# Moving three quarters of a segment softmax's scans into the stage that feeds them

## The chip, the core and the metric

The kernel runs on one NeuronCore of a Trainium2 chip. The metric is the device time of one execution in microseconds (us), the median over several runs. The core has five instruction queues: PE (matrix products and transposes), DVE (the vector engine), ACT (the scalar engine), POOL (GpSimd, here the issuer of indirect transfers) and SP (the issuer of plain transfers). Each runs its own program in order, and they meet only at semaphores.

## The reference

Two graph layers run over 100,000 nodes of 128 features and 25,000 edges sorted by destination. The first is an attention layer with 4 heads of 16 channels, the second a weighted neighbour sum. Only the attention's softmax over the edges of one destination matters here:

```python
alpha = jnp.sum(q[dst] * k_e, axis=-1) / jnp.sqrt(jnp.float32(C))
alpha = _segment_softmax(alpha, dst, n)
msg = (v[src] + ee) * alpha[..., None]
out = jax.ops.segment_sum(msg, dst, num_segments=n).reshape(n, H * C)
x_r = xm @ W_skip + b_skip
beta = jax.nn.sigmoid(jnp.concatenate([out, x_r, out - x_r], axis=-1) @ W_beta)
out = beta * x_r + (1.0 - beta) * out
```

`_segment_softmax` takes the maximum of `alpha` over each run of equal destinations, the exponential of the difference, and divides by the sum over the run.

## The kernel before, in words

The edges lie as 128 partitions times T = 196 columns, each partition holding 196 consecutive edges. The nodes lie as 196 groups of 512. The program has these stages:

- **Stage A** (`step_a`, 196 steps and a few more for the pipeline's tail) does two things in one step. The *edge* part gathers the source and destination rows of 128 edges (POOL), transposes them (PE), forms keys, values and queries (PE) and stores per edge 64 values into `val` (ACT) and 4 logits into `alpha` (DVE). The *dense* part loads a group of 512 node rows twice (plain and transposed, SP), forms the layer's output for nodes without edges (PE), gates it, normalises it (ACT, DVE) and stores it to the table `h_tab` (ACT's queue). The gate is a chain over engines: PE's product `pd`, ACT's exponential `em` (L681, L683), DVE's `ep`, `beta` (L989, L998) and four products into `hpre` (L1005). At the head of a DVE step stands the small product `prod` (L985) for the edges of two steps ago; after it DVE waits for `em`.
- **The scans** (L1020 to L1089, nearly all on DVE) turn `alpha` and `val` into softmax sums over runs. A scan walks along the 196 columns of a partition; a run that crosses from one partition to the next is joined by transposing the partitions' totals (PE), scanning them and transposing back. In order: 4 running maxima over heads (L1024), the join of the maxima, the maxima corrected (L1037), logits and decays taken below the maximum (L1041 to L1043), their exponentials (ACT, L768 and L769), 4 running products of the decays (L1051), 4 running sums of the weights (L1054), the values multiplied by the weights (L1057), 64 running sums of the values (L1062), the join of the sums, and the correction of all sums (L1077 to L1083).
- **Stage B** (`b1_...` interleaved with `d2_...`) turns the sums back to rows, gates and normalises them, scatters them into `h_tab` (POOL) and begins the second layer.

While the scans run, SP copies 57 groups of `h_tab` to `h_two` (L358) and then loads the first groups of stage B from there (L355).

The lines that the prediction speaks of are L681 and L683 (`em`), L735 to L740 (ACT's copies of edge products), L721 (ACT's normalised rows), L985 to L1005 (DVE's step), L464 and L467 (gathers), and the scans above.

Of the kernel before, what the change touches and what calls it, by code (L numbers as in the profile page):

```python
# [23 lines left out]
FAR = 1e38  # L24
NZ = 3
# [43 lines left out]
def gnn_kernel(nc, x, xT, src, dst, ea, eaT, ew, w_n2mT, w_edgeT, w_q, b_q, w_k, b_k, w_v, b_v,  # L69
# [13 lines left out]
    UV = 12  # L83

# [11 lines left out]
    with ExitStack() as ctx:  # L96
# [22 lines left out]
        def scan_part(first, n):  # L119
            return scan_buf[:, H * first:H * (first + n)].rearrange("p (h t) -> p h t", h=H)  # L120
        rmax = scan_part(0, T + 1)
        decay = scan_part(T + 1, T)
        cdec = scan_part(2 * T + 1, T)
        rden = scan_part(3 * T + 1, T)
# [4 lines left out]
        ones_t = sb("ones_t", [P, T])  # L129
# [12 lines left out]
        o3 = sb("o3", [P, 2, 2 * DM])  # L142
        xg = sb("xg", [P, U, GN])
        hd_own = sb("hd_own", [P, 2 * D])
        oT_own = sb("oT_own", [P, P])
        oT = [ring_b[:, 0, :], ring_b[:, 1, :], oT_own[:, :]]
        hd2 = [ring_a[:, 0:2, :].rearrange("p a f -> p (a f)"), ring_a[:, 2:4, :].rearrange("p a f -> p (a f)"),
               ring_b[:, 2:4, :].rearrange("p a f -> p (a f)"), hd_own[:, :]]
# [25 lines left out]
        def mean_of(ju, i):  # L174
# [57 lines left out]
        carm = sb("carm", [P, H])  # L232
# [4 lines left out]
            "w_in", "fill_e", "pad_in", "ea_cp", "ea_cp2", "z_cp", "edge_in", "edge_in2", "padded", "id0", "id1", "fills", "gp_fill", "wprod", "wcopy",  # L237
# [6 lines left out]
            "sc", "sc_pe", "sc_act",  # L244
# [274 lines left out]
        def _(pe):  # L519
# [51 lines left out]
            pe.transpose(pt[:, 1, 0:H], cumT[0:H, 0:P], ident[0:H, 0:H]).then_inc(S["sc_pe"], 1)  # L571
# [117 lines left out]
        def _(act):  # L689
# [36 lines left out]

            def step_a(k, u, it):
                if live(k, 2, T):
# [37 lines left out]

            act.wait_ge(S["sc"], 3)
            act.activation(decay[:, :, :], decay[:, :, :], ACT.Exp).then_inc(S["sc_act"], 1)  # L768
            act.activation(alpha[:, :, :], alpha[:, :, :], ACT.Exp).then_inc(S["sc_act"], 1)  # L769
# [93 lines left out]
        def _(dve):  # L863
# [21 lines left out]
            dve.memset(ones3[:, :], 1.0)  # L885
            link(dve.memset(ones_t[:, :], 1.0))
# [73 lines left out]
            dve.tensor_copy(em[:, 0, 0:1], ones_t[:, 0:1]).then_inc(S["wcopy"], 1)  # L960
# [18 lines left out]

            def step_a(k, u, it):  # L980
# [39 lines left out]
            dve.wait_ge(S["v_a"], T)  # L1020
            dve.wait_ge(S["na_d1"], T)
            dve.wait_ge(S["al_a"], T)
            for h in range(H):
# [251 lines left out]
```

## Time and profile before

| | |
|---|---|
| median of three runs | 1750.45 us (1749.05 to 1753.67) |
| the profiled execution | 1754.77 us |
| its span, first to last instruction | 1753.2 us |
| busy in the span: DVE, PE, ACT, POOL | 76%, 71%, 70%, 60% |
| DMA, mean over the span | 212 GB/s |

The profile is of one execution. Its busy shares are averages over stages with different limits, so the rows below are taken stage by stage. A row of the timeline gives the start in us from the span's start, how long it took, engine, line, operation, what it writes and reads, shapes, the count of instructions merged into it, and in brackets how long the engine stood idle before it and what ended that. "issue" is idle time in which the engine waited for nothing that the profile shows; "remote" is a release whose source it does not know.

### The profile page before, as it was taken

How to read it: one execution, taken by the hardware profiler on the slowest of the kernel's cores; microseconds unless marked ns; L12 is line 12 of the kernel's file. 1: busy time of each engine (PE TensorE's matmuls, PEld its weight loads, DVE VectorE, ACT ScalarE, POOL GpSimd, SP SyncE). 2: the span in 40 equal slices, each digit the busy share in tenths (PEclk: the TensorE clock that was granted, in tenths of full speed). 3: DMA queues.
4: the chain of work that ended last, by engine and by line, in shares of the span. 5: the costliest groups of instructions: out<-in, count | busy, mean ns of one | idle time of the engine just before them, and what ended most of it. 6: DMA issues, size and time to landing. Idle time of an engine off the chain costs nothing.

```text
span 1753.2 us, 34395 instructions
## 1 busy us (share of the span) xinstructions
PE 1243.9 (71%) x9183; PEld 1097.5 (63%) x9183; DVE 1326.3 (76%) x4874; ACT 1230.6 (70%) x4223; POOL 1045.3 (60%) x1182
## 2 busy tenths in 40 slices
PE   0788888888888880067777777677888866675752
PEld 0677777777777770056667666566666655565642
DVE  2677777778777788977877778699999976464653
ACT  0699999999999992047877778799999962222221
POOL 0666666666666640025655555788888846666665
PEclk9999999999999995589999999899999988677785
DMA  4799999999999987414444444899999942232221
GB/s 139 250 307 306 304 306 304 303 303 307 306 305 307 306 287 253 148 53 141 157 148 143 148 141 139 277 285 287 287 286 290 294 141 86 74 93 76 77 81 39
DMA packets 210146, 371.98 MB, mean 212 GB/s; under 512 B 36740, under 2 KB 67821, under 8 KB 208935
## 3 DMA queue, kind: packets, MB, share of 16 engines
q1 hardware_dynamic: 120822, 200.48, 35.6%
q10 hardware_dynamic: 57771, 108.12, 16.7%
q0 software_dynamic: 31360, 61.17, 14.1%
q8 instruction: 77, 1.26, 0.3%
q14 instruction: 116, 0.95, 0.2%
HBM read 231.39 MB, written 161.37 MB: 224 GB/s over the span
## 4 chain that ended last, share of the span: by engine, by line
DVE 33%; ACT 31%; issue 12%; PE 11%; another core or an unknown queue 7%; DMA 3%; POOL 1%; DVEq 1%; SPq 1%; ACTq 0%; POOLq 0%
ACT scan_buf L721 9%; ACT hout L721 9%; DVE stats L966 7%; DVE hpre L1005 3%; DVE hpre L1147 3%; ACT big L740 3%; ACT scan_buf L800 2%; DVE hpre L1217 2%; ACT em L681 2%; PE pd L593 2%; DVE scan_buf L1111 2%; DVE val L1062 2%; PE pd L594 2%; DVE hout L976 1%
## 5 line engine op out<-in xcount | busy, mean ns | idle before, releaser
L966 DVE BATCH_NORM_STATS2 stats<-hpre 128x6 f32<-128x256 f32 x882 | 334.8, 421 | 1.8
L464 POOL DMA_INDIRECT ring_a<-in_x,gidx x196 | 185.6, 947 | 212.7 <-PE pt L554 139.1
L721 ACT ACTIVATE hout<-hpre,nb,rs 128x128 f32<-128x128 f32 x686 | 294.2, 484 | 3.1 <-DVE hout L976 1.7
L721 ACT ACTIVATE scan_buf<-hpre,nb,rs 128x128 f32<-128x128 f32 x686 | 293.7, 484 | 1.8 <-issue 0.8
L1005 DVE SCALAR_TENSOR_TENSOR hpre<-pd,beta,xg 128x128 f32<-128x128 f32 x784 | 220.8, 345 | 28.0
L563 PE MATMUL pd<-w_sx,scan_buf 128*128 128x129 f32 x1568 | 229.1, 275 | 0.0
L481 POOL DMA_INDIRECT h_tab<-ring_a,sidx x100 | 99.1, 991 | 206.2 <-ACT ring_a L792 181.7
L467 POOL DMA_INDIRECT ring_b<-in_x,gidx x196 | 185.7, 948 | 60.2 <-issue 60.2
L497 POOL DMA_INDIRECT big<-h_tab,gidx x196 | 193.8, 989 | 35.4 <-POOL big L503 29.8
L616 PEld LDWEIGHTS pk<-w_sb,scan_buf 128*128 128x128 f32 x1568 | 208.9, 194 | 6.9
L563 PEld LDWEIGHTS pd<-w_sx,scan_buf 128*128 128x128 f32 x1568 | 206.4, 191 | 2.6
L616 PE MATMUL pk<-w_sb,scan_buf 128*128 128x128 f32 x1568 | 207.8, 276 | 0.0
L560 PE MATMUL pd<-bias,ones 128*128 128x258 bf16 x392 | 107.7, 275 | 89.8 <-issue 72.8
L681 ACT ACTIVATE em<-pd,top_c 128x4 f32<-128x4 f32 (+1 forms) x294 | 78.4, 267 | 101.8 <-remote 46.0
L1217 DVE SCALAR_TENSOR_TENSOR hpre<-pair,pfar,pk 128x128 f32<-128x128 f32 x196 | 54.6, 341 | 119.3 <-remote 99.7
L512 POOL DMA_INDIRECT out_z<-hout,sidx x100 | 102.8, 1028 | 70.3 <-DVE hout L976 41.9
L552 PE MATMUL pt<-bias,ones 128*128 128x256 bf16 x784 | 118.5, 274 | 27.9 <-DMA r_o<-r_o 27.9
L858 ACT ACTIVATE scan_buf<-pd 128x512 f32<-128x512 f32 x49 | 29.0, 592 | 153.6 <-remote 116.0
L512 POOL DMA_INDIRECT out_z<-scan_buf,sidx x96 | 98.2, 1023 | 50.2 <-issue 26.5
L613 PE MATMUL pk<-bias,ones 128*128 128x512 bf16 x196 | 77.1, 393 | 64.3 <-ACT scan_buf L800 36.3
L989 DVE TENSOR_SCALAR ep<-em 128x4 f32<-128x4 f32 x196 | 42.9, 219 | 105.2 <-issue 101.4
L675 ACT ACTIVATE lv<-stats,eps_c 128x4 f32<-128x4 f32 x245 | 71.2, 291 | 72.8 <-DVE stats L966 70.1
(194 smaller groups left out, 3662.7 us busy)
## 6 DMA issues: line engine op xcount, KB each, us to landing
xg<-in_x SPq DMA_DIRECT2D x196, 256.0 KB
scan_buf<-in_xT SPq DMA_DIRECT2D x196, 256.0 KB
val<-h_tab SPq DMA_DIRECT2D x139, 256.0 KB
h_tab<-hout ACTq DMA_DIRECT2D x98, 256.0 KB
h_tab<-scan_buf ACTq DMA_DIRECT2D x98, 256.0 KB
out_z<-hout ACTq DMA_DIRECT2D x98, 256.0 KB
out_z<-scan_buf ACTq DMA_DIRECT2D x98, 256.0 KB
h_two<-h_tab SPq DMA_DIRECT2D x57, 256.0 KB, 9.5
```

Of the source, the lines that this page charges most:

```text
L464: gp.indirect_dma_start(out=ring_a[:, u, :], out_offset=None, in_=x[:, :], in_offset=bass.IndirectOffsetOnAxis(ap=gidx[:, k, 0:1], axis=0))\
L467: gp.indirect_dma_start(out=ring_b[:, u, :], out_offset=None, in_=x[:, :], in_offset=bass.IndirectOffsetOnAxis(ap=gidx[:, k, 1:2], axis=0))\
L497: gp.indirect_dma_start(out=agg[:, k, :], out_offset=None, in_=h_tab[:, :], in_offset=bass.IndirectOffsetOnAxis(ap=gidx[:, k, 0:1], axis=0))\
L512: gp.indirect_dma_start(out=out[:, :], out_offset=bass.IndirectOffsetOnAxis(ap=sidx[:, k:k + 1], axis=0), in_=hout[q % U][:, i * D:(i + 1) ...
L552: pe.matmul(pt[:, u % 2, 2 * P:4 * P], ones3[:, :], bias3[:, 0:2 * P], start=True, stop=True)
L560: pe.matmul(pd[:, u % 2, 2 * b:2 * b + 2, 0:D + 1], ones3[:, :], bias_x2, start=True, stop=False)
L563: mm = pe.matmul(pd[:, u % 2, j, 0:D + 1], xgT[:, u, j * P:(j + 1) * P], w_sx[:, 0:D + 1], start=False, stop=j % 2 == 1)
L616: mm = pe.matmul(pk[:, g % 2, i * D:(i + 1) * D], xgT[:, g % 2, i * P:(i + 1) * P], w1_sb[:, :], start=False, stop=i == NJ - 1)
L681: act.activation(e, logit, ACT.Relu, bias=top_c[:, 0:1], scale=sign).then_inc(cl_sem, 1)
L721: ins = act.activation(hout[ju][:, i * D:(i + 1) * D], hpre[:, ju, i * D:(i + 1) * D], ACT.Identity, bias=nb_of(ju, i), scale=rs_of(ju, i))
L966: ins = dve.bn_stats(stats[:, ju, i, :, :].rearrange("p j s -> p (j s)"), two)
L1005: ins = dve.scalar_tensor_tensor(out=hpre[:, u, i * D:(i + 1) * D], in0=pd[:, u % 2, i, 0:D], scalar=beta[:, u % 2, i:i + 1], in1=xg[:, u, ...
```

## The change

The 196 columns are cut into four chunks of TC = 49. The first three chunks are scanned inside stage A, each while the next chunk's edges arrive; the fourth is scanned after stage A. For this the running maxima are kept per partition, without the value carried in from the partition before: `mloc`, which replaces `rmax`. The carry is brought in afterwards, by the factors `fade` (for a partition's totals) and `cexp` (per column, in place of `cdec`), which are exponentials of differences of maxima.

Inside stage A a new function `scan_piece(k)` stands on DVE between `prod` and `ep`. In the 49 steps that follow a chunk it does: two steps with two maxima scans each, two steps with two subtractions each, one step with one addition (then ACT takes the exponentials, `chunk_exps`, at the head of its next step), eight steps with two products of 196 columns each, and 34 steps with two scans of 49 columns each. After stage A the same functions run over the last chunk, at full width.

```diff
+    TC = T // 4
+    SCANS = H + H * C
...
+        cexp = scan_part(0, T)
+        own = sb("own", [P, 5 * D])
+        mloc = [own[:, 0:2 * (T + 1)].rearrange("p (h t) -> p h t", h=2), sb("mloc_b", [P, 2, T + 1])[:, :, :]]
+        decay = own[:, 2 * (T + 1):2 * (T + 1) + H * TC].rearrange("p (h t) -> p h t", h=H)
...
+            def chunk_exps(c):
+                cols = slice(c * TC, (c + 1) * TC)
+                act.wait_ge(S["log_a"], c + 1)
+                act.activation(decay, decay, ACT.Exp)
+                act.activation(alpha[:, :, cols], alpha[:, :, cols], ACT.Exp).then_inc(S["sc_act"], 1)
+
             def step_a(k, u, it):
+                c = k // TC - 1
+                if 0 <= c < 3 and k % TC == 2 + 5:
+                    chunk_exps(c)
...
+            def local_max(c, h):
+                m = mloc[h // 2]
+                return dve.tensor_tensor_scan(m[:, h % 2, 1 + c * TC:1 + (c + 1) * TC], far[:, c * TC:(c + 1) * TC],
+                                              alpha[:, h, c * TC:(c + 1) * TC],
+                                              m[:, h % 2, c * TC:c * TC + 1] if c else -FAR, ALU.add, ALU.max)
...
+            def run_scan(c, i):
+                a, b = c * TC, (c + 1) * TC
+                h = i if i < H else (i - H) // C
+                row = alpha[:, h, :] if i < H else val[:, h, (i - H) % C, :]
+                return dve.tensor_tensor_scan(row[:, a:b], decay[:, h, :], row[:, a:b],
+                                              row[:, a - 1:a] if c else 0.0, ALU.mult, ALU.add)
+
+            def scan_piece(k):
+                c, s = (k - 2) // TC - 1, (k - 2) % TC
+                if c < 0:
+                    return
+                if s < 2:
+                    dve.wait_ge(S["al_a"], (c + 1) * TC)
+                    last_piece()
+                    local_max(c, 2 * s)
+                    piece_done(local_max(c, 2 * s + 1))
+                elif s < 4:
+                    last_piece()
+                    piece_done(below_max(c, s - 2))
+                elif s == 4:
+                    last_piece()
+                    cut_runs(c).then_inc(S["log_a"], 1)
+                elif 7 <= s < 15:
+                    dve.wait_ge(S["sc_act"], c + 1)
+                    dve.wait_ge(S["v_a"], (c + 1) * TC)
+                    weigh(c, 2 * (s - 7), 4)
+                    piece_done(weigh(c, 2 * (s - 7) + 1, 4))
+                elif s >= 15:
+                    last_piece()
+                    run_scan(c, 2 * (s - 15))
+                    piece_done(run_scan(c, 2 * (s - 15) + 1))
+
             def step_a(k, u, it):
                 if live(k, 2, T):
...
                     dve.scalar_tensor_tensor(out=prod[:, ju % 2, :], in0=pk[:, ju % 2, 0:DM], scalar=QSCALE,
                                              in1=q_sb[:, ju % 2, :], op0=ALU.mult, op1=ALU.mult).then_inc(S["pr_a"], 1)
+                scan_piece(k)
                 if live(k, 0, T):
                     wait(dve, S["em_d1"], k + 1)
...
-            for h in range(H):
-                dve.tensor_tensor_scan(cdec[:, h, :], decay[:, h, :], ones_t[:, :], 1.0, ALU.mult, ALU.mult)
-            dve.wait_ge(S["sc_act"], 2)
+            dve.wait_ge(S["v_a"], T)
+            dve.wait_ge(S["sc_act"], 4)
             for h in range(H):
-                dve.tensor_tensor_scan(rden[:, h, :], decay[:, h, :], alpha[:, h, :], 0.0, ALU.mult, ALU.add)
+                weigh(3, h, 1)
...
+            for i in range(SCANS):
+                ins = run_scan(3, i)
             link(ins)
```

On DVE, in a step of stage A, there stood before (`prod` is the head of the step, `ep` the first instruction that needs `em`):

```order
L985 SCALAR_TENSOR_TENSOR prod<-pk,q_sb 128x64
L989 TENSOR_SCALAR ep<-em 128x4
L994 TENSOR_REDUCE alpha<-prod 128x4
L998 RECIPROCAL beta<-ep 128x4
L1005 SCALAR_TENSOR_TENSOR hpre<-pd,beta,xg 128x128 x4
L971 SCALAR_TENSOR_TENSOR nb<-stats,rs 128x4
```

and there stands now, in one of the 34 steps of a chunk that scan values (`own` holds the decays; a scan is listed under the name SCALAR_TENSOR_TENSOR):

```order
L1065 SCALAR_TENSOR_TENSOR prod<-pk,q_sb 128x64
L1032 SCALAR_TENSOR_TENSOR val<-own,val 128x49 x2
L1070 TENSOR_SCALAR ep<-em 128x4
L1075 TENSOR_REDUCE alpha<-prod 128x4
L1079 RECIPROCAL beta<-ep 128x4
L1086 SCALAR_TENSOR_TENSOR hpre<-pd,beta,xg 128x128 x4
L985 SCALAR_TENSOR_TENSOR nb<-stats,rs 128x4
```

Two scans of 49 columns have moved in front of the gate; the rest of the step is as it was.

After stage A, DVE had this before (from the last subtraction to the first copy for the join of the sums):

```order
L1043 TENSOR_TENSOR scan_buf<-scan_buf,far 128x784
L1051 SCALAR_TENSOR_TENSOR scan_buf<-scan_buf,ones_t 128x196 x4
L1054 SCALAR_TENSOR_TENSOR scan_buf<-scan_buf,alpha 128x196 x4
L1057 TENSOR_TENSOR val<-val,alpha 128x3136 x4
L1062 SCALAR_TENSOR_TENSOR val<-scan_buf,val 128x196 x64
L1064 COPY hpre<-val 128x64
```

and has this now (from the last chunk's addition to the first product for the join):

```order
L1018 TENSOR_TENSOR own<-own,far 128x196
L1113 MEMSET hpre 4x1
L1115 COPY hpre<-pt 4x128
L1116 SCALAR_TENSOR_TENSOR hpre<-hpre,pt 4x128
L1025 TENSOR_TENSOR val<-val,alpha 128x16x49 x4
L1124 COPY carm<-pt 128x8
L1126 TENSOR_SCALAR scan_buf<-own,carm 128x196 x2
L1126 TENSOR_SCALAR scan_buf<-mloc_b,carm 128x196 x2
L1134 TENSOR_TENSOR scan_buf<-pfar,scan_buf 128x784
L1032 SCALAR_TENSOR_TENSOR alpha<-own,alpha 128x49 x4
L1032 SCALAR_TENSOR_TENSOR val<-own,val 128x49 x64
L1141 TENSOR_TENSOR hpre<-val,fade 128x64
```

The multiplications and the 68 scans that stay there work on 49 columns instead of 196, and the correction factors (L1126, L1134) are new.

## Rows read from the trace of the kernel before

**Rows 1.** The page: busy tenths of DVE and ACT in 40 slices of the span.
```profile
DVE  2677777778777788977877778699999976464653
ACT  0699999999999992047877778799999962222221
```
**Rows 2.** Groups by line, 100 to 600 us: busy us, mean ns, idle before.
```profile
L464 POOL DMA_INDIRECT ring_a<-in_x,gidx x161 | 152.2, 945 | 146.1 <-PE pt L554 118.5 <-issue 24.4 <-remote 3.1
...
L681 ACT ACTIVATE em<-pd,top_c 128x4 f32<-128x4 f32 x161 | 44.0, 273 | 21.0 <-remote 19.3 <-PE pd L563 1.6
...
L989 DVE TENSOR_SCALAR ep<-em 128x4 f32<-128x4 f32 x161 | 35.6, 221 | 77.3 <-issue 76.7 <-ACT em L683 0.7
```
**Rows 3.** Busy us in a window (PE, PEld, DVE, ACT, POOL), PEclk, DMA share, GB/s.
```profile
300.00:400.00 100.00, 85.21 (x711) 76.98 (x710) 79.37 (x356) 94.64 (x355) 60.73 (x66) 1.00 0.95 304
```
**Rows 4.** Timeline of DVE, two steps in the middle of stage A.
```profile
302.23 0.21 DVE L985 SCALAR_TENSOR_TENSOR prod<-pk,q_sb 128x64 f32<-128x64 f32 x1
303.10 0.17 DVE L989 TENSOR_SCALAR ep<-em 128x4 f32<-128x4 f32 x1 [0.65 <-issue]
...
305.46 0.20 DVE L985 SCALAR_TENSOR_TENSOR prod<-pk,q_sb 128x64 f32<-128x64 f32 x1
306.01 0.28 DVE L989 TENSOR_SCALAR ep<-em 128x4 f32<-128x4 f32 x1 [0.34 <-issue]
```
**Rows 5.** Timeline of DVE, two early steps with no wait.
```profile
58.74 0.21 DVE L985 SCALAR_TENSOR_TENSOR prod<-pk,q_sb 128x64 f32<-128x64 f32 x1
...
61.23 0.20 DVE L985 SCALAR_TENSOR_TENSOR prod<-pk,q_sb 128x64 f32<-128x64 f32 x1
```
**Rows 6.** Timeline of DVE, from the end of stage A to stage B.
```profile
666.93 1.94 DVE L1024 TENSOR_TENSOR_SCAN scan_buf<-far,alpha 128x196 f32<-128x196 f32 x4 [2.59 <-ACT scan_buf L721]
...
670.14 0.41 DVE L1031 TENSOR_TENSOR_SCAN hpre<-hpre,pt 4x128 f32<-4x128 f32 x1
...
671.17 1.42 DVE L1037 SCALAR_TENSOR_TENSOR scan_buf<-pfar,carm,scan_buf 128x196 f32<-128x196 f32 x4
672.63 0.98 DVE L1041 TENSOR_TENSOR alpha<-alpha,scan_buf 128x784 f32<-128x784 f32 x1
...
680.11 13.41 DVE L1057 TENSOR_TENSOR val<-val,alpha 128x3136 f32<-128x3136 f32 x4
693.55 29.36 DVE L1062 TENSOR_TENSOR_SCAN val<-scan_buf,val 128x196 f32<-128x196 f32 x64
722.95 0.22 DVE L1064 COPY hpre<-val 128x64 f32<-128x64 f32 x1
...
753.41 0.57 DVE L1089 TENSOR_TENSOR_SCAN pfar<-same,ones_t 128x196 f32<-128x196 f32 x1
753.89 0.58 DVE L1094 TENSOR_TENSOR o<-val,alpha 128x128 f32<-128x128 f32 x2
```
**Rows 7.** Timeline of ACT in the same stretch: the exponentials.
```profile
675.53 0.86 ACT L768 ACTIVATE scan_buf<-scan_buf 128x784 f32<-128x784 f32 x1 [8.69 <-DVE scan_buf L1043]
676.30 0.84 ACT L769 ACTIVATE alpha<-alpha 128x784 f32<-128x784 f32 x1
```
**Rows 8.** Timelines of SP and PE: copies, first loads, first use.
```profile
669.63 36.80 SPq L358 DMA_DIRECT2D h_two<-h_tab  x57
720.63 1.76 SPq L355 DMA_DIRECT2D xg<-h_two  x4
...
758.82 1.06 PE L606 MATMUL pt<-ident,xg 128*128 128x128 f32 x4
```
**Rows 9.** Timelines of DVE and POOL: a two-input product beside scatters.
```profile
755.85 0.39 DVE L1094 TENSOR_TENSOR o<-val,alpha 128x128 f32<-128x128 f32 x1 [0.58 <-PE pt L584]
...
780.98 0.39 DVE L1094 TENSOR_TENSOR o<-val,alpha 128x128 f32<-128x128 f32 x1
...
779.79 0.97 POOL L481 DMA_INDIRECT h_tab<-hd_own,sidx  x1 [3.36 <-ACT hd_own L792]
781.07 1.07 POOL L481 DMA_INDIRECT h_tab<-hd_own,sidx  x1 [0.30 <-issue]
```

More of the change, by code:

```diff
@@ L884, in _ @@
             dve.memset(pair[:, :, :], 1.0)
-            dve.memset(ones3[:, :], 1.0)
-            link(dve.memset(ones_t[:, :], 1.0))
+            for m in mloc:
+                dve.memset(m[:, :, 0:1], -FAR)
+            link(dve.memset(ones3[:, :], 1.0))
             dve.wait_ge(S["edge_in"], 7 * 16)
@@ L978, in normalise, with piece_done, last_piece @@
                 return ins
+            pieces = [0]
+            def piece_done(ins):
+                pieces[0] += 1
+                ins.then_inc(S["piece_a"], 1)
+            def last_piece():
+                wait(dve, S["piece_a"], pieces[0])
+            def local_max(c, h):
[3 more added lines that the diff above has]
+                                              m[:, h % 2, c * TC:c * TC + 1] if c else -FAR, ALU.add, ALU.max)
@@ L1032, in _ @@
                 .then_inc(S["sc"], 1)
+            dve.wait_ge(S["v_a"], T)
+            dve.wait_ge(S["sc_act"], 4)
+            for h in range(H):
+                weigh(3, h, 1)
+            dve.wait_ge(S["mm_d1"], G)
             dve.wait_ge(S["sc_pe"], 2)
-            dve.tensor_copy(carm[:, :], pt[:, 1, 0:H])
-            link(dve.tensor_copy(rmax[:, :, 0], pt[:, 1, 0:H]))
+            link(dve.tensor_copy(carm[:, :], pt[:, 1, 0:2 * H]))
             for h in range(H):
-                ins = dve.scalar_tensor_tensor(out=rmax[:, h, 1:T + 1], in0=pfar[:, :], scalar=carm[:, h:h + 1],
-                                               in1=rmax[:, h, 1:T + 1], op0=ALU.add, op1=ALU.max)
@@ L1039, in _ @@
-            link(ins)
-            dve.tensor_tensor(alpha[:, :, :], alpha[:, :, :], rmax[:, :, 1:T + 1], ALU.subtract)
-            link(dve.tensor_tensor(decay[:, :, :], rmax[:, :, 0:T], rmax[:, :, 1:T + 1], ALU.subtract))
-            dve.tensor_tensor(decay[:, :, :], decay[:, :, :],
-                              far[:, :].rearrange("p (a t) -> p a t", a=1).to_broadcast([P, H, T]), ALU.add)\
-                .then_inc(S["sc"], 1)
-            dve.wait_ge(S["sc_act"], 1)
-            for q in range(U):
-                dve.wait_ge(ring["h_st"][q], last)
@@ L1068, in _ @@
-            dve.tensor_copy(sum_b[:, DM:DM + H], cdec[:, :, T - 1]).then_inc(S["sc"], 1)
+                dve.tensor_scalar(cexp[:, h, :], mloc[h // 2][:, h % 2, 1:T + 1], carm[:, h:h + 1], -LEAD,
+                                  ALU.subtract, ALU.max)
+            dve.scalar_tensor_tensor(out=fade[:, H:2 * H], in0=carm[:, 0:H], scalar=pfar[:, T - 1:T],
+                                     in1=carm[:, H:2 * H], op0=ALU.add, op1=ALU.subtract)
+            for i in range(2):
+                ins = dve.tensor_tensor(fade[:, 2 * i:2 * i + 2], mloc[i][:, :, T], carm[:, H + 2 * i:H + 2 * i + 2],
+                                        ALU.subtract)
@@ L1073, in _ @@
                                    ALU.mult, ALU.add).then_inc(S["sc"], 1)
+            for q in range(U):
+                dve.wait_ge(ring["h_st"][q], last)
             dve.wait_ge(S["sc_pe"], 4)
```

93 lines of the change are left out of this document (53 added, 40 removed).

## The prediction

> **What bounds the kernel now.** I began with the page, which says where each engine is busy. In slices 3 to 15 DVE shows 7 or 8 tenths and ACT 9: stage A. In slices 16 and 17 ACT shows 2 and then 0 while DVE shows 8 and 9: the scans, with everybody waiting for one engine [rows 1]. A change there is worth its full time only if nothing else needs that stretch, and the work has to go into a stage that has room, so I read both.
>
> Stage A by windows: ACT is busy 94.64 of 100 us, DVE 79.37, DMA 95% [rows 3]. By groups, 500 us hold 161 steps, so a step takes 3.106 us. ACT's only long wait is 21.0 us ahead of `em`; DVE waits 77.3 us ahead of `ep`, 0.48 us a step [rows 2]. So ACT sets the pace, held up now and then by a product that comes late. The timeline shows DVE's room where the change puts its work: between the end of `prod` and `ep` lie 0.65 us in one step and 0.34 in the next [rows 4]. Early in the stage, where DVE waits for nothing, a step takes it 61.23 - 58.74 = 2.49 us [rows 5]. DVE therefore has between 0.34 and 0.65 us to give per step, in the mean about 0.5 (0.48 of waiting; 3.106 - 2.49 = 0.62 if its own handovers close up too).
>
> The stretch after stage A: DVE starts the maxima at 666.93, when ACT's last rows are done, and reaches the copies for the join of the sums at 722.95 [rows 6]. That is 56.0 us, of which 29.4 are the 64 value scans and 13.4 the multiplications. Beside it SP's copies start at 669.63 and are done before the load at 720.63, so 51.0 us are taken there too [rows 8]: this is the second line to the end, and the first thing to look at when the first gets shorter.
>
> **The change, part by part.** The sum is made against the profiled execution's 1754.77 us (its span of 1753.2 and 1.6 around it), 4.3 over the median of 1750.45; I take the difference over to the median.
>
> *Removed:* the 56.0 us from 666.93 to 722.95.
>
> *Added in the same stretch.* First the price of a 49-column scan, which no row shows. Back to back a 196-column one takes 29.36 / 64 = 0.459 us; alone it takes 0.57, and one of 128 columns 0.41 [rows 6]. From below: in proportion, 0.459 / 4 = 0.115. From above: 0.41, the shortest scan shown. The line through the two lone ones, 0.57 - 147 x 0.16 / 68, gives 0.22 at 49, and back to back it must be somewhat less. I take 0.20, nearest to that line, since the scans of later chunks also read their start value from memory.
> - Maxima: 4 x 0.20 and three small copies, 1.1.
> - Subtractions and the addition: five operations of 98 to 196 columns. A product of 3136 columns takes 13.41 / 4 = 3.35, that is 1.07 ns a column, and 784 columns alone take 0.98, so some 0.14 on top [rows 6]. 4 x 0.17 + 0.27 and two handovers: 1.0.
> - Join of the maxima: its transposes run beside the subtractions; its scan of 0.41 [rows 6] and one copy stay, 0.8.
> - Exponentials of the last chunk on ACT: 784 columns take 0.86 and follow at 0.77 [rows 7]; 196 take at least 0.2. Two start when the addition is done and end about when the join's scan does: 0.2 of waiting.
> - Multiplications on a quarter: 13.41 / 4 = 3.4.
> - Correction factors: four of 196 columns at no more than 1.42 / 4 [rows 6], one of 784 at 0.98, four small ones, 2.9. Their exponentials on ACT lie beside the scans that follow and cost nothing; without that cover they would cost the 0.86 of a full-width one.
> - 68 scans: 68 x 0.20 = 13.6 (68 x 0.115 = 7.8 to 68 x 0.41 = 27.9).
> - Drains and handovers 0.3.
>
> Sum 23.3. From the join of the sums on, both kernels have the same operations. The stretch shrinks by 56.0 - 23.3 = 32.7 us.
>
> The Trainium skill bears on the scan's price. "VectorE: DVE Perf Modes" (section on the TRN2 errata) gives a vector instruction a fixed 58 cycles at 0.96 GHz whatever its size, so that cutting one into four pays it four times; "DVE: opcode table, instruction layouts, handler registers and perf-mode slots" (section 6) lets a scan run at half an element per cycle. That makes (58 + 392) / 0.96 = 0.469 us for 196 columns, which the trace's 0.459 agrees with, and (58 + 98) / 0.96 = 0.163 for 49, which no row here shows. By it the 68 scans are 11.1 and the stretch 20.8 us.
>
> *Added in stage A, on DVE.* In the 34 scanning steps of a chunk 2 x 0.20 = 0.40 us, ahead of `ep`. The need is 2.49 + 0.40 = 2.89 against a step of 3.106. In the longer kind of step the 0.65 hides it wholly, in the shorter kind it stands over by some 0.1. In the 8 multiplying steps 2 x 0.27 = 0.54 (196 columns at 1.07 ns and part of the 0.14): 3.03 against 3.106. What waits behind a late `ep` is `beta`, the four products into `hpre`, and by those PE's next `pd`, SP's next loads, which stand behind a wait for them, and ACT's normalisation. ACT's busy time and its waits ahead of `em` make 94.64 + 100 x 21.0 / 500 = 98.8 of 100 us [rows 2, 3], so it hardly ever waits for DVE's products: they lie ready, and 0.1 should not reach it. I put 0 on the path, and up to 0.1 x 147 = 14.7 if every step of the three chunks passes it on.
>
> *Added in stage A, on ACT.* Three times two exponentials of 196 columns at the head of a step: between 0.19 (a quarter of 0.77) and 0.86 each, 0.29 taken, 1.7 us in all. ACT has no room (94.64 of 100), so this counts. Its waits cover nothing for sure: ACT's new wait for the addition is for work that DVE did a step before, and DVE's wait for the exponentials comes two steps later. Queued behind ACT's wait would be its edge copies and `em`. With small overruns I take 2 us for stage A (0 to 12).
>
> *The copies.* They start from the last store of stage A and keep their 51.0 us. The first product of stage B that needs a loaded group starts 758.82 - 753.89 = 4.9 us after stage B's first DVE work [rows 6, 8]. In the new kernel that work starts at 753.89 - 32.7 = 721.2, so the group is needed at 726.1, 5.5 us after the load is issued. At the 304 GB/s of stage A [rows 3] all four loads of 256 KB take 3.5 us, so at least 2 us are left. A stretch that shrank by more than about 35 us would wait here.
>
> Total: 1754.77 - 32.7 + 2 = 1724.1 for the profiled execution, and 1720 for the median.
>
> **Rivals.**
> 1. *Cheap scans, and the copies take over.* At 0.115 to 0.16 a scan the stretch would shrink by 35 to 38, and the copies stop it at 35: 1715. The wait would show ahead of PE's first transposes of `xg`. For it: proportion. Against it: two lone scans whose line does not go through zero.
> 2. *DVE paces the chunk steps.* If the handovers take more than in the early steps, each of the 147 steps grows by 0.1: 1720 + 15 = 1735. For it: DVE would be at over 90% in a loop where it and ACT alternate. Against it: the 2.49 contain all handovers.
> 3. *Scans as dear as the shortest shown.* At 0.41 the stretch keeps 14.3 more, and the 102 scanning steps need 2.49 + 0.82 = 3.31, 0.2 too much, 20.8: 1755, no change. Against it: that scan reads its input from PSUM and stood alone.
> 4. *DVE waits for GpSimd, slower.* The new instructions read two operands from SBUF, and POOL is at its gathers 60.73 of 100 us, 0.945 each [rows 2, 3]. If such an instruction had to wait for a running gather to end, the mean rest would be 0.945 / 2, times 0.61 for the chance of meeting one: 0.29 each, 0.58 for a pair. The need is then 2.49 + 0.40 + 0.58 = 3.47, 0.36 over, and 147 steps make 53 us: 1773. It decides from 32.7 / 147 = 0.22 us a step. Against it: the two-input product of stage B takes 0.39 us beside no scatter and 0.39 on top of one, and it is the scatter that gets longer, 1.07 against 0.97 [rows 9]. So the price falls on POOL, which waits 118.5 us for PE anyhow [rows 2]. The Trainium skill, "SBUF — State Buffer" (section "Who interferes with whom"), says that a vector instruction with two SBUF inputs and a GpSimd one that reads SBUF block each other in full, whichever starts first holding the port. By that rule this rival would hold; the trace shows only POOL's side of it, and only 0.10 us of the 0.30 that overlap.
>
> **How the numbers follow.** The forecast has 0.72, rival 1 0.10, rival 2 0.10, rival 3 0.03, rival 4 0.05. A measurement of this kernel can tell 0.3%, about 5 us, from no change. Forecast and rivals 1 and 2 are faster (0.92), rival 3 is the same (0.03), rival 4 slower (0.05). The forecast's own range is 1714 to 1730 (scans at 0.16 to 0.26, stage A 0 to 6). Down to rival 1 and up to rival 2 the range is 1711 to 1737; it leaves rivals 3 and 4 out.
>
> **What would show it.** In the profile of the changed kernel: scans of 49 columns that follow each other every 0.20 us (68 in 13.6 us after stage A); 23 us from the first maxima to the first product for the join; stage A's last ACT rows within 2 us of where they are now, at about 669; in a chunk's steps an `ep` whose wait has shrunk from 0.34 to 0.65 towards nothing, with ACT at 94% or more; the first `xg` transposes of stage B without a wait. I am wrong if stage A ends later than 680, if a scan takes over 0.3, or if PE waits there for SP's loads.

## The result, and the profile after

The changed kernel took 1716.82 us (median of ten runs, 1711.01 to 1723.65), the kernel before 1744.67 us (also ten): a ratio of 0.9842 with a 95% interval of 0.9814 to 0.9869. In a second set of runs it was 1715.81 against 1746.18, a ratio of 0.9829 (0.9800 to 0.9858). So the change takes off 28 to 30 us, 1.6 to 1.7%; forecast were 30.4 us (1750.45 to 1720).

The page of the changed kernel, tenths of busy time in 40 slices, as in [rows 1]:

```profile
DVE  2777899989998998877877786899999975464553
ACT  0899999999999994177877786899999952222220
```

DVE now shows 8 and 9 tenths where it showed 7 and 8 (slices 5 to 16), and the two slices in which ACT shows 2 and 0 tenths beside DVE's scans now show 4 and 1. The timeline of DVE from the first maxima after stage A to stage B's first product, the counterpart of [rows 6] (start us, duration us, engine, line, operation, operands, shapes, count, idle before):

```profile
658.37 0.53 DVE L1006 TENSOR_TENSOR_SCAN own<-far,own,alpha 128x49 f32<-128x49 f32 x2 [2.24 <-ACT scan_buf L724]
...
661.50 3.63 DVE L1025 TENSOR_TENSOR val<-val,alpha 128x784 f32<-128x784 f32 x4
...
667.47 0.95 DVE L1032 TENSOR_TENSOR_SCAN alpha<-own,alpha 128x49 f32<-128x49 f32 x4
668.33 13.62 DVE L1032 TENSOR_TENSOR_SCAN val<-own,val 128x49 f32<-128x49 f32 x64
681.98 0.26 DVE L1141 TENSOR_TENSOR hpre<-val,fade 128x64 f32<-128x64 f32 x1
...
713.07 0.58 DVE L1173 TENSOR_TENSOR own<-val,alpha 128x128 f32<-128x128 f32 x2
```

From the first maxima to the join of the sums 681.98 - 658.37 = 23.6 us pass, where there were 56.0. From the first maxima to stage B it is 54.7 us, where there were 753.89 - 666.93 = 87.0: 32.3 us less. The 64 value scans of the last chunk take 13.62 / 64 = 0.213 us each.

SP's copies and first loads, and PE's first use of a loaded group, as in [rows 8]:

```profile
661.11 36.74 SPq L360 DMA_DIRECT2D h_two<-h_tab  x57
712.24 1.76 SPq L357 DMA_DIRECT2D xg<-h_two  x4
...
717.99 1.06 PE L609 MATMUL pt<-ident,xg 128*128 128x128 f32 x4
```

From the start of the copies to the first load 51.1 us pass, as before, and PE's transposes of `xg` have no bracket: they do not wait. But the load is now issued 0.8 us ahead of stage B's first work (713.07), where it was 33 us ahead.

Stage A itself, by groups from 100 to 600 us and in the window of 300 to 400 us, as in [rows 2, 3]:

```profile
L466 POOL DMA_INDIRECT ring_a<-in_x,gidx x161 | 153.4, 953 | 147.0 <-PE pt L556 117.9 <-issue 22.0 <-remote 7.2
...
L684 ACT ACTIVATE em<-pd,top_c 128x4 f32<-128x4 f32 x160 | 43.8, 274 | 20.3 <-remote 17.0 <-PE pd L565 2.8
...
L1070 DVE TENSOR_SCALAR ep<-em 128x4 f32<-128x4 f32 x161 | 33.8, 210 | 32.3 <-issue 30.1 <-ACT em L686 0.9
```
```profile
300.00:400.00 100.00, 85.56 (x711) 77.02 (x708) 90.03 (x413) 94.65 (x356) 61.01 (x65) 1.00 0.95 305
```

DVE's busy time rises from 79.37 to 90.03 us in 100, its wait ahead of `ep` falls from 77.3 to 32.3 us, and everything else reads as before: 161 steps in 500 us, the same share of ACT, of the transfers and of POOL, the same wait ahead of `em`. Two steps of DVE in the second chunk, as in [rows 4]:

```profile
420.16 0.20 DVE L1065 SCALAR_TENSOR_TENSOR prod<-pk,q_sb 128x64 f32<-128x64 f32 x1
420.29 0.52 DVE L1032 TENSOR_TENSOR_SCAN val<-own,val 128x49 f32<-128x49 f32 x2
420.72 0.28 DVE L1070 TENSOR_SCALAR ep<-em 128x4 f32<-128x4 f32 x1
...
423.20 0.21 DVE L1065 SCALAR_TENSOR_TENSOR prod<-pk,q_sb 128x64 f32<-128x64 f32 x1
423.32 0.53 DVE L1032 TENSOR_TENSOR_SCAN val<-own,val 128x49 f32<-128x49 f32 x2
424.08 0.17 DVE L1070 TENSOR_SCALAR ep<-em 128x4 f32<-128x4 f32 x1 [0.23 <-issue]
```

The two scans fill the shorter kind of step, and of the longer kind 0.23 us of waiting are left.

Where the 42 us between the two profiled executions are (1754.77 to 1712.82): 32.3 in the stretch, and 10.9 at the head, which the change does not touch. There DVE waits for one small transfer, in the kernel before until 34.88 us, in the changed one until 20.94:

```profile
34.88 0.28 DVE L900 TENSOR_REDUCE val<-val 1x1 int32<-1x128 f32 x1 [16.94 <-DMA val<-val]
```
```profile
20.94 0.27 DVE L914 TENSOR_REDUCE val<-val 1x1 int32<-1x128 f32 x1 [3.21 <-DMA val<-val]
```

That is scatter between executions: in the experiments the same wait comes out long or short with no relation to the edit (stage A's first `em` starts between 41 and 54 us). Two profiles must therefore be compared by stage and not by their ends. The rest is stage A, 608.3 instead of 606.1 us from its first to its 196th `em`, and about 1 us less in stages B and C.

### The profile page after: what moved, and what is told of

The parts are those of the page before. It is cut to its first block, busy times and chain, and to the rows that moved or that the text cites. A ratio compares the mean times of both kernels' runs of the same rounds, so it can differ in the third digit from the quotient of the medians.

```text
span 1711.2 us, 34719 instructions
## 1 busy us (share of the span) xinstructions
PE 1244.4 (73%) x9184; PEld 1097.7 (64%) x9184; DVE 1346.8 (79%) x5156; ACT 1231.0 (72%) x4231; POOL 1044.0 (61%) x1182
## 4 chain that ended last, share of the span: by engine, by line
ACT 39%; DVE 26%; issue 11%; PE 11%; another core or an unknown queue 7%; DMA 2%; POOL 1%; SPq 1%; DVEq 0%; ACTq 0%; POOLq 0%
ACT hout L724 11%; ACT scan_buf L724 11%; DVE stats L980 4%; ACT scan_buf L813 4%; DVE hpre L1086 3%; ACT big L752 3%; ACT em L684 2%; DVE hpre L1296 2%; PE pd L596 2%; PE pk L619 2%; PE pd L597 2%; DVE hpre L1226 2%; DVE hout L990 2%; ACT lv L765 2%
## 5 line engine op out<-in xcount | busy, mean ns | idle before, releaser
L469 POOL DMA_INDIRECT ring_b<-in_x,gidx x196 | 185.4, 946 | 60.2 <-issue 60.2
L678 ACT ACTIVATE lv<-stats,eps_c 128x4 f32<-128x4 f32 x245 | 71.3, 291 | 77.3 <-DVE stats L980 71.3
L562 PEld LDWEIGHTS pd<-bias,ones 128*128 128x128 bf16 x392 | 38.3, 98 | 131.7 <-issue 122.1
```

The lines of the kernel that those rows point to most:

```text
L469: gp.indirect_dma_start(out=ring_b[:, u, :], out_offset=None, in_=x[:, :], in_offset=bass.IndirectOffsetOnAxis(ap=gidx[:, k, 1:2], axis=0))\
L562: pe.matmul(pd[:, u % 2, 2 * b:2 * b + 2, 0:D + 1], ones3[:, :], bias_x2, start=True, stop=False)
```

## The experiments

The runs were made on several chips, whose pace in stage A differs by up to 2%. Every kernel has steps 16 to 51 of stage A without any piece, so the length of steps 51 to 195, over that of steps 16 to 51, compares the kernels of different chips. Both are read from ACT's second instruction for `em`.

| kernel | steps 16 to 51, us | steps 51 to 195, us | ratio |
|---|---|---|---|
| before | 108.5 | 446.7 | 4.116 |
| changed | 108.7 | 448.1 | 4.124 |
| changed, again | 109.1 | 448.2 | 4.108 |
| changed, the last 64 value scans left out | 108.9 | 448.6 | 4.119 |
| changed, with SP's edit alone (see the last version) | 110.5 | 455.1 | 4.118 |
| no pieces | 110.1 | 453.2 | 4.116 |
| all four chunks after stage A | 110.1 | 453.3 | 4.117 |
| pieces, but no exponentials | 111.6 | 455.3 | 4.080 |
| four scans a step | 110.0 | 469.4 | 4.268 |
| one copy more on ACT | 108.9 | 450.1 | 4.134 |
| two products more on PE | 110.1 | 457.1 | 4.151 |
| half the plain load | 110.7 | 456.1 | 4.119 |

### The cut without the move

```diff
-                if c < 0:
-                    return
+                return
...
+            for c in range(3):
+                for h in range(H):
+                    ins = local_max(c, h)
+                link(ins)
...
+                for i in range(SCANS):
+                    ins = run_scan(c, i)
+                link(ins)
```

> The changed kernel with all four chunks after stage A, one after the other, by the same instructions: the cut and the maxima per partition stay, the move into stage A is undone. Theory (the cut by itself costs, the move pays): each chunk adds some 1.0 for maxima, 1.0 for differences, 1.3 of waiting for the exponentials, 3.6 of products and 68 x 0.22 = 15 of scans, 22 us in all; the stretch after stage A is 23.6 + 3 x 22 = 90 us against 56.0 before the change, stage A falls back to 606, and the time is 1717 + 64 = about 1781, 2% slower than before the change. Rival (the work itself became cheaper through the maxima per partition, and that is where part of the 32 us came from): the stretch is below 56 + 10, and the time within 0.5% of before.

Measured: 1809.28 us against 1772.15 on that chip. The ratio with its interval, 1.0165 (1.0101 to 1.0230), is not the quotient of these two medians, which is 1.021 and lies within that interval. Timeline of DVE after stage A:

```profile
675.92 0.41 DVE L1005 TENSOR_TENSOR_SCAN own<-far,alpha 128x49 f32<-128x49 f32 x2 [2.51 <-ACT scan_buf L724]
...
682.83 9.71 DVE L1031 TENSOR_TENSOR_SCAN val<-own,val 128x49 f32<-128x49 f32 x64
...
699.96 13.61 DVE L1031 TENSOR_TENSOR_SCAN val<-own,val 128x49 f32<-128x49 f32 x64
...
734.65 0.53 DVE L1005 TENSOR_TENSOR_SCAN own<-far,own,alpha 128x49 f32<-128x49 f32 x2
...
758.19 0.26 DVE L1152 TENSOR_TENSOR hpre<-val,fade 128x64 f32<-128x64 f32 x1
```

The stretch is 758.19 - 675.92 = 82.3 us against 56.0 before the change: the cut alone costs 26 us, and the gain is the move of 734.65 - 675.92 = 58.7 us out of it. I expected 90. In the times the interval of the ratio stands for 18 to 41 us over the kernel before, so the 26 lie within it. The first chunk is cheaper than the others, and the two rows of 64 say why: its scans start from a constant and take 9.71 / 64 = 0.152 us each, while the scans of a later chunk start from a value in memory, one per partition, and take 0.213. The operation, the shapes and the tiles are the same. A start value read from memory costs 0.061 us; the last version below shows it once more, with both kinds side by side.

### No pieces, and pieces without the exponentials

```diff
-                if c < 0:
-                    return
+                return
...
-                if 0 <= c < 3 and k % TC == 2 + 5:
-                    chunk_exps(c)
```

> The changed kernel without its pieces in stage A: DVE does none of the 147 steps' scans, differences and products, and ACT none of the six exponentials there, so three quarters of the softmax are left out; the last chunk is done as before. Measured by stage A from its first to its 196th `em`: 606.1 us in the kernel before, 608.3 in the changed one. My theory (the pieces lie in DVE's waits, and what they cost is small): the stage takes 606 to 606.5, and the stretch after it still about 23.6. If the pieces cost more than the comparison with the kernel before shows (say, because something else in the changed kernel made stage A shorter by several us), the stage falls well below 605. If they cost nothing and the 2 us are scatter between executions, it stays at 608.

The second kernel keeps DVE's pieces and leaves out only the last two lines of that diff (and takes comparisons in two places of DVE's work).

> The changed kernel with all of DVE's pieces in stage A, and without ACT's six exponentials there (weights and decays of the first three chunks are 0 or 1 from a comparison that takes the place of a subtraction or an addition, one for one, so DVE's work is the same). Stage A from its first to its 196th `em`, 608.3 in the changed kernel. Theory 1, the 2 us are ACT's: six exponentials of 0.36 us take 2.2 on the engine that sets the pace, so the stage falls to about 606.1. Theory 2, they are DVE's late `ep`: the stage stays at 608.3, and ACT waits longer ahead of `em` in the chunks' steps than in the kernel before.

Measured: 4.116 without any piece and 4.080 without the exponentials, 4.124 and 4.108 with everything, 4.116 before. One hundredth is 1.1 us. The first two runs of the changed kernel are 1.7 us apart, and two more kernels with the same stage A, 4.119 and 4.118, lie between them. The exponentials show little where they stand: the step that holds them and the next add up to 18.9 us over the three chunks (18.8 in the second run), where six steps of that stage take 18.7 in the mean and the same six of the kernel before took 18.2. So they cost 0.1 to 0.7 us, of the 1.6 that they take from start to start (in the first chunk 217.36 - 216.83 = 0.53 us in the timeline of ACT, times three). Neither theory of the second kernel on the 2 us of stage A was right, and of the first kernel's readings the last holds: the 2 us are the scatter of one execution, and all the pieces together cost 0, give or take 2 us. (The second kernel's low ratio comes from its slow steps 16 to 51, which no edit touches.)

### Four scans a step

```diff
                     last_piece()
+                    for spare in (oT[2][:, 78:78 + TC], carn[:, 0:TC]):
+                        dve.tensor_tensor_scan(spare, far[:, c * TC:(c + 1) * TC], far[:, c * TC:(c + 1) * TC],
+                                               top_c[:, 0:1], ALU.min, ALU.min)
                     run_scan(c, 2 * (s - 15))
```

> The changed kernel with four scans instead of two in each of the 102 scanning steps of stage A; the two added ones read a constant row and write to memory that nothing reads, so the result is the same. Two scans took 0.52 us together in stage A. Theory 1 (DVE's need was 2.49 + 0.52 = 3.01 of a step's 3.106 and the room is now used up): four make 2.49 + 1.04 = 3.53, 0.42 too much, and stage A grows by 30 to 43 us, with DVE's wait ahead of `ep` gone in those steps and ACT waiting ahead of `em` for it. Theory 2 (DVE set the pace of the chunk steps already with two): all of 102 x 0.52 = 53 us. Theory 3 (half a step is still free, and the profile's wait ahead of `ep`, 0.20 us a step in the mean, is only what the pieces' order leaves): under 10 us.

Measured: steps 51 to 195 take 469.4 us, on the same chip 453.2 without pieces: 16 us. They are 0.8 in the first chunk's 49 steps, 8.5 in the second's, 7.0 in the third's. One step of DVE in the second, and ACT's groups from 420 to 500 us (busy us, mean ns, idle before):

```profile
421.43 0.20 DVE L1068 SCALAR_TENSOR_TENSOR prod<-pk,q_sb 128x64 f32<-128x64 f32 x1
421.55 0.31 DVE L1058 TENSOR_TENSOR_SCAN own<-far,top_c 128x49 f32<-128x49 f32 x1
...
421.99 0.50 DVE L1032 TENSOR_TENSOR_SCAN val<-own,val 128x49 f32<-128x49 f32 x2
422.41 0.14 DVE L1073 TENSOR_SCALAR ep<-em 128x4 f32<-128x4 f32 x1
```
```profile
L724 ACT ACTIVATE hout<-hpre,nb,rs 128x128 f32<-128x128 f32 x48 | 20.9, 482 | 3.8 <-DVE nb L985 2.3 <-issue 1.5
L724 ACT ACTIVATE scan_buf<-hpre,nb,rs 128x128 f32<-128x128 f32 x46 | 20.0, 483 | 5.3 <-DVE nb L985 5.3
```

Theory 1 holds in kind, at half its size: I had priced a scan by its duration, 0.26, and in a row they cost only 0.215 each (422.41 - 421.55 = 0.86 for four). The need is 2.49 + 0.86 = 3.35 us against 154.6 / 49 = 3.155 on this chip, 0.2 too much in 34 steps, 6.6 us a chunk. With two scans the need is 2.92, and DVE has 0.2 us left. In the first chunk, where two of the four start from a constant, the need is about 0.1 less, and nearly all is hidden. When DVE is late, ACT waits for it ahead of its normalised rows (`nb`), not ahead of `em`.

### How far the copies let the stretch shrink

```diff
-            for i in range(SCANS):
+            for i in range(H):
                 ins = run_scan(3, i)
```

> The changed kernel without the 64 value scans of the last chunk, which are left out. It makes the stretch after stage A 13.6 us shorter. Theory (SP's copies are the second line, and with them stage B's loads, which are issued 51 us after the copies begin): DVE's first product for stage B comes 13.6 us earlier, about 49 us behind the 196th `em`, but PE waits some 8 to 11 us for the loaded groups ahead of its first `xg` transposes, and the first `relu` of the second layer comes only 2 to 4 us earlier, measured from the 196th `em` (75.0 us in the changed kernel, so 71 to 73). Rival (the loads have much slack, and 35 us was no cap): no wait ahead of those transposes and all of 13.6 us gained, 61.4 us.

Measured, in the timelines of DVE, SP and PE:

```profile
699.85 0.57 DVE L1173 TENSOR_TENSOR own<-val,alpha 128x128 f32<-128x128 f32 x2
...
711.68 1.76 SPq L357 DMA_DIRECT2D xg<-h_two  x4
...
714.25 1.12 PE L609 MATMUL pt<-ident,xg 128*128 128x128 f32 x4 [9.28 <-DMA xg<-h_two]
```

Stage B's first product comes 49.3 us behind the 196th `em`, 13.3 earlier than in the changed kernel on the same chip (62.6). But PE waits 9.28 us for the loads, and the second layer's first `relu` comes 72.62 us behind that `em` against 74.85: of 13.3 us, 2.2 arrive. The second line to the end is where the prediction put it.

### What sets the pace of stage A

The forecast took ACT for the engine without room. Three kernels put that to the test.

```diff
+                if TC + 2 <= k < T:
+                    act.activation(carn[:, 0:DM], far[:, 0:DM], ACT.Copy)
```

> The changed kernel with one more instruction of ACT in each of the 145 steps in which pieces are scanned: a copy of 64 columns into memory that nothing reads; the result is the same. It takes some 0.15 to 0.25 us. Theory 1 (ACT sets the pace of stage A and has no room, on which I costed its six exponentials in full): stage A grows by 145 x 0.2 = 22 to 36 us. Theory 2 (something else holds the step, the transfers that are 95% busy for instance, and ACT has some room in a step that its busy share hides): under 10 us, and then the six exponentials cost nothing either.

Measured: steps 51 to 195 take 450.1 us, 2 more than in the changed kernel on the same chip. ACT's groups from 100 to 600 us, and its window of 300 to 400 us:

```profile
L684 ACT ACTIVATE em<-pd,top_c 128x4 f32<-128x4 f32 x160 | 43.5, 272 | 14.9 <-remote 8.6 <-PE pd L565 4.1
...
L741 ACT ACTIVATE carn<-far 128x64 f32<-128x64 f32 x128 | 32.8, 256 | 0.2 <-issue 0.2
```
```profile
300.00:400.00 100.00, 85.36 (x709) 76.96 (x709) 89.92 (x415) 97.35 (x389) 60.23 (x65) 1.00 0.93 304
```

ACT took on 145 copies of 0.256 us, 37 us by their durations, and the steps grew by 2 us (by the ratios 1 to 3), about what two runs of one kernel differ by. Its busy share went from 94.65 to 97.35 only, at least in part because the durations of its instructions overlap, as the timeline shows:

```profile
301.63 0.26 ACT L741 ACTIVATE carn<-far 128x64 f32<-128x64 f32 x1
301.80 0.27 ACT L749 ACTIVATE val<-pk 128x64 f32<-128x64 f32 x1
```

The copy ends at 301.89, 0.09 us behind the start of the next instruction. From its start to that start are 0.17 us; at that distance the 145 copies take up 25 us and not 37. A share of 94.6% was not "no room". The Trainium skill, "ScalarE: Activation LUTs" (section "What ACT_TABLE_LOAD costs"), says that instructions of this engine that follow each other overlap by about 93 ns; these two overlap by 0.09 us, which agrees.

The second kernel moves fewer bytes:

```diff
-                    sp.dma_start(xg[:, u, :], rows_of(x, k)).then_inc(ring["xg_in"][u], 16)
+                    n = GN if k < TC else GN // 2
+                    sp.dma_start(xg[:, u, 0:n], rows_of(x, k)[:, 0:n]).then_inc(ring["xg_in"][u], 16)
```

> The changed kernel with only half of each plain group of node rows loaded from step 49 of stage A on, 128 KB of 256 (the other half keeps older rows, so the dense part of those groups is left out in half). A step moves 304 GB/s x 3.106 us = 944 KB. Theory 1 (the transfers set the pace of stage A, as an ACT that took on 37 us of copies without lengthening the stage suggests): without 14% of the bytes the step gets shorter, until DVE with its two scans is the bound (2.49 + 0.43 = 2.92 in a scanning step), so stage A loses 10 to 27 us in its 147 steps, and DVE's wait ahead of `ep` goes to nothing. Theory 2 (the chain over ACT and PE sets it, as I predicted): the stage keeps its length within 3 us, and DMA's share falls to some 0.82.

```profile
300.00:400.00 100.00, 83.72 (x697) 75.52 (x696) 88.15 (x405) 92.74 (x348) 59.12 (x64) 1.00 0.85 257
```

The transfers fall to 85% and 257 GB/s, and the stage keeps its length (4.119): theory 2, as far as the transfers go. The third puts more on PE:

```diff
-                    for w in range(4):
+                    for w in range(4 if k < TC + 2 else 6):
                         pe.matmul(pt[:, u % 2, 2 * P:4 * P], ones3[:, :], bias3[:, 0:2 * P], start=True, stop=True)
```

> The changed kernel with six instead of four of PE's products of a constant (256 columns, overwritten at once) in each step of stage A from step 51 on; steps 16 to 51 are as before and serve as the measure of this chip. Two of them add 0.22 us of PE's time to a step; the result is the same. Neither 37 us more on ACT nor 14% fewer bytes moved stage A, and PE shows 0.47 us of waiting a step ahead of its product `pd`. Theory 1 (PE is the pace: what it does in a step and the chain from its `pd` over ACT and DVE back to it follow each other, so its waiting is no room): steps 51 to 195 grow by 145 x 0.22 = 32 us, at least by 20. Theory 2 (the waiting is room): they grow by less than 5 us.

PE's group for `pd` from 200 to 600 us, in this kernel and in the changed one:

```profile
L562 PE MATMUL pd<-bias,ones 128*128 128x258 bf16 x252 | 69.2, 275 | 34.6 <-issue 32.3 <-DVE hpre L1086 1.1 <-DMA scan_buf<-in_xT 0.2
```
```profile
L562 PE MATMUL pd<-bias,ones 128*128 128x258 bf16 x256 | 70.1, 274 | 60.2 <-issue 51.8 <-DVE hpre L1086 6.8 <-DMA scan_buf<-in_xT 1.5
```

PE's wait gave way, from 60.2 to 34.6 us, and the steps grew by 3 to 5 us where 32 were added (4.151 against 4.108 to 4.124). So ACT, PE, the bytes of a transfer and DVE each have room in a step, and no one of them is the pace alone. The edits were made one at a time, and which chain of handovers makes the step 3.1 us long stays open.

### A version after these results

The changed kernel once more, on the chip on which the version with three edits was then timed:

> The changed kernel once more, unedited, on the chip on which the next runs are made, as the measure for them and for the result. On another chip it was 0.9842 of the time before. Theory: again 0.98 to 0.988 of the kernel before on this chip, with 49 steps of stage A (first to 196th `em`) within 2 us of a kernel without pieces and the first product for stage B about 62.5 us behind the 196th `em`.

Measured: 0.9829, and the first product for stage B 62.6 us behind the 196th `em`, as expected. The three edits together:

```diff
-    TC = T // 4
+    CB = (0, 54, 106, 157, T)
+    TC = 54
...
+            def carry(c):
+                return dve.tensor_tensor(carried, val[:, :, :, CB[c] - 1],
+                                         decay[:, :, 0:1].to_broadcast([P, H, C]), ALU.mult)
+            def fold(c):
+                a = CB[c]
+                return dve.tensor_tensor(val[:, :, :, a], val[:, :, :, a], carried, ALU.add)
...
-                                              row[:, a - 1:a] if c else 0.0, ALU.mult, ALU.add)
+                                              row[:, a - 1:a] if c and i < H else 0.0, ALU.mult, ALU.add)
...
+            for g in range(U):
+                load_h(g)
-            for g in range(GC):
+            for g in range(U, GC):
                 sp.dma_start(rows_of(h_two, g), rows_of(h_tab, g)).then_inc(S["h_cp"], 16)
```

> A version after what the runs showed, three edits on the changed kernel with the whole computation: chunks of 54, 52, 51 and 39 columns instead of 49 each, so that less is left for after stage A; the value carried in from the chunk before is added to the first column by two small operations, so that the 64 value scans start from a constant (0.15 us instead of 0.21 at 49 columns); and the first four groups of stage B are loaded ahead of the copies, so that the copies stop nothing before the scatters. Theory: the last chunk's value scans take 64 x 0.13 = 8.3 instead of 13.6, its products 0.75 less, the two added operations 0.7: the stretch is 5.5 us shorter, stage A is as long as before or 1 us shorter, and the time is 5 to 6 us (0.3%) under the changed kernel on the same chip. Rival (the steps with three scans, in the third chunk, pass stage A's end on): stage A grows by as much, and the time is the same.

Measured: 1706.97 us (1703.03 to 1712.34) against 1746.18 before and 1715.81 of the changed kernel on that chip; over the kernel before 0.9783 (0.9754 to 0.9811). Against the changed kernel the means of five runs each differ by 8.3 us, and a 95% interval worked out from those ten times reaches from 3.4 to 13.3. DVE, SP and PE:

```profile
668.69 0.87 DVE L1047 TENSOR_TENSOR_SCAN alpha<-own,alpha 128x39 f32<-128x39 f32 x4
669.48 8.37 DVE L1047 TENSOR_TENSOR_SCAN val<-own,val 128x39 f32<-128x39 f32 x64
...
708.97 0.58 DVE L1201 TENSOR_TENSOR own<-val,alpha 128x128 f32<-128x128 f32 x2
...
662.82 1.75 SPq L358 DMA_DIRECT2D xg<-h_tab  x4
664.62 34.88 SPq L365 DMA_DIRECT2D h_two<-h_tab  x53
...
713.89 1.06 PE L612 MATMUL pt<-ident,xg 128*128 128x128 f32 x4
```

64 scans of 39 columns take 8.37 us (0.131 each). The four scans of the weights just before them, as wide but still with a start value from memory, take 669.48 - 668.69 = 0.79 us up to the start of the first value scan, 0.198 each: 0.067 more. The first product for stage B comes 57.0 us behind the 196th `em`, 5.65 earlier, and the third chunk's three scans a step cost nothing: steps 51 to 195 take 448.5 us, in the changed kernel on that chip 448.2. The expected 5.5 us are there; the rest of the 8.3 is within the interval. Two of the edits apart:

> The version of three edits without the one on SP: chunks of 54, 52, 51 and 39 columns and the carried value added ahead of the value scans, with the copies ahead of stage B's loads as in the changed kernel. The stretch was 5.65 us shorter with these two edits. Theory (the loads of stage B then come late): PE waits some 3 us ahead of its first `xg` transposes, and of the 5.65 us 2 to 3.5 are gained, so the time is 3 to 6 us over that of the version with all three. Rival (the copies' place costs nothing): the time of the two versions is the same.

> The changed kernel with the edit on SP alone: the first four groups of stage B are loaded ahead of the copies and not copied (53 copies instead of 57). In the changed kernel PE does not wait for them. Theory: nothing to gain, since the loads were in time: within 2 us of the changed kernel on this chip. Rival (loads and copies that end earlier leave the transfers free for stage B's start): 3 us or more under it.

With the chunks and the carried value alone the ratio to before is 0.9820 (0.9794 to 0.9845), with SP's edit alone 0.9834 (0.9801 to 0.9867). Those two ran on one chip, 3.8 us apart in the median, with overlapping intervals. PE's wait in the first of them is there, but smaller than the 3 us I expected:

```profile
722.19 0.66 PE L610 MATMUL pt<-ident,xg 128*128 128x128 f32 x4 [0.93 <-DMA xg<-h_two]
```

The changed kernel was not timed on that chip. Its ratios on the others, 0.9842 and 0.9829, lie on both sides of the 0.9834, so SP's edit alone gains nothing that shows. Beside the other two edits it takes away that wait, about 1 us in the profile. Whether it is worth more in the time is not settled: the versions with and without it, 0.9783 and 0.9820, were timed on different chips, and their intervals overlap.

## Why the prediction was right, and where it was not

- **The stretch.** 23.3 us forecast, 23.6 measured, 32.7 to be saved and 32.3 saved. The scan was taken at 0.20 and took 0.213, which adds 0.9; the multiplications were 3.6 instead of 3.4; the small parts were a little cheaper. The choice of 0.20 went by the line through two lone scans, 0.22 at 49 columns, "and back to back somewhat less". What decided was the half-sentence after it: the start value from memory, 0.061 us of the 0.213, to which I gave no price. Both lone scans of that line start from a constant (1.0 in L1089, -FAR in L1031), and back to back such a scan takes 0.152 at 49 columns. So 0.20 was too dear for the scan that the line describes, by nearly as much as the start value then cost: that it came so near is in part luck. Of the Trainium skill's rule ("VectorE: DVE Perf Modes", section on the TRN2 errata, with "DVE: opcode table, instruction layouts, handler registers and perf-mode slots", section 6) I had worked out an estimate of 0.163. Scans that start from a constant take 0.152 at 49 columns and 0.131 at 39, so the rule's estimates (0.163 and 0.142) agree with them to 0.011 us; it does not hold for those that start from memory.
- **Stage A, DVE.** The two scans lie in DVE's wait, as forecast: the wait fell from 77.3 to 32.3 us and the stage kept its length. The doubled scans showed the end of that room, at a need of about 3.1 to 3.2 us.
- **Stage A, ACT: the step that failed.** "ACT sets the pace", "ACT has no room (94.64 of 100), so this counts", and the 1.7 us of exponentials that make the 2 us of stage A. The exponentials cost 0.1 to 0.7 us, and ACT took 37 us of copies (25 from start to start) while the steps grew by 1 to 3. The total of +2 agreed with the one profile by chance; what remains is 0, give or take 2. The mistake was to add up busy share and waits of an engine to 98.8% and to conclude that it had no room: the shown durations overlap, and a wait can close up. On the sum it cost 2 us, so the forecast held.
- **The copies.** 51.1 us measured against 51.0 taken over, a margin of 2 to 3 us forecast. With 5.65 us off, PE waits 0.93 us, with 13.3 off 9.28: the loads come in time for a stretch that is 4 to 5 us shorter still, a little more than I had put it at.
- **The rivals.** Scans cheap enough to meet the copies (1): no, 0.213, though the cap is real. DVE pacing the chunk steps (2): no, from four scans a step on. Scans at 0.41 (3): no. DVE held by GpSimd's gathers (4): no. The pair of scans at 420.29 takes 0.52 us, with a gather running from 420.07 to 421.02; another pair at 655.43, with no gather since 638.06, takes 0.52 too:

```profile
420.07 0.95 POOL L466 DMA_INDIRECT ring_a<-in_x,gidx  x1 [0.30 <-issue]
...
637.11 0.95 POOL L469 DMA_INDIRECT ring_b<-in_x,gidx  x1 [0.30 <-issue]
```
```profile
655.43 0.52 DVE L1032 TENSOR_TENSOR_SCAN val<-own,val 128x49 f32<-128x49 f32 x2
```

  The gathers went from 945 to 953 ns in the mean. The full block that the Trainium skill states for a GpSimd instruction that reads SBUF ("SBUF — State Buffer", "Who interferes with whom") does not show between these scans and these gathers on either side; the measurement decides. Whether a gather is such a reader, as I took it to be, no run here shows.
- **The execution's own time.** I carried the profiled execution's 4.3 us over the median on, and that went well, with luck in it. The profile after stands 4.0 us under its median, with a head that is 10.9 us shorter than the other's, and so the two profiles' ends differ by 42 us where the medians differ by 28. For the same reason the sign "stage A's last ACT rows at about 669" was missed by 8.5 us (SP's copies, which wait for their stores, start at 661.11 instead of 669.63). And the median of ten runs puts the kernel before at 1744.67 us, 5.8 under the 1750.45 of the forecast: the same 30.7 us off that would have been 1714, about as far under the measured 1716.82 as 1720 lies over it.

## What to carry to other kernels

Work that one engine does alone between two stages can move into a stage that looks full, if that engine waits there in every step: the room is that wait, the price of the pieces is their distance from start to start, and the second line to the end (here copies of 51 us) says how much of the gain can arrive. A busy share near 95% does not prove that an engine sets the pace; a small load added to it, in one run, does tell.

## What the runs showed of the hardware

- A scan whose start value is one number per partition in memory takes 0.213 us for 49 columns, with a constant 0.152; at 39 columns it is 0.198 and 0.131. Adding the carried value to the first column by two operations of 64 columns (0.26 and 0.28 us) replaces 64 such start values.
- In stage A none of 37 us more on ACT (by durations), 32 us more on PE or 14% fewer bytes of load moved the 145 steps of 3.1 us by more than 5 us in all.
- One small transfer at the head of the program landed up to 14 us earlier or later from one execution to the next, about half of what the change itself is worth: DVE goes on behind it at 20.7 to 20.9 us in ten of the fourteen profiles, at 34.2 to 35.1 in four.
